# Eight ring places instead of nine, and twelve scale rows spread during the K and V projections

## What was changed

The scale rows of gate 0, gate 1 and up 1 (12 rows) are spread by TensorE behind the twelve blocks of K 0, K 1 and V 0, one row behind each block, through three free PSUM banks, and ScalarE copies them to SBUF, where they stay. Up 0 keeps the old way with four rows; gate 2, up 2, gate 3 and up 3 are copied by DMA, the last of them seeded from ScalarE's queue. The scale rows are loaded second of all transfers and split in high and low parts at once. The space comes from the ring, which has eight places, and from the two early copies. Left out of the diff are hunks that only drop the old place of the splitting and reorder the rows on the host.

```diff
@@ -44,7 +44,7 @@
 ZERO_WIDTH = FW + DM
 
 
-RAW_SLOTS = 9
+RAW_SLOTS = 8
 SPLIT_SLOTS = 6
 PIECE = 2
 
...
@@ -54,6 +54,7 @@
 
 
 SCALE_ROWS = 32
+SCALES_USED = 16
 SCALE_LO = 64
 SCALE_PARTS = SCALE_LO + SCALE_ROWS
 
...
@@ -128,13 +129,20 @@
         _p.scaled = _n
 GATE_UP_BLOCKS = 2 * KT
 DOWN_BLOCKS = FC * GATE_UP_BLOCKS
-COPIED_CHUNKS = [CHUNK[kind, j] for j in range(1, FC) for kind in ("gate", "up")][1:]
-EARLY_COPIES, MIDDLE_COPIES = 2, 3
+KEPT_CHUNKS = [CHUNK["gate", 0], CHUNK["gate", 1], CHUNK["up", 1]]
+SPREAD_CHUNKS = [CHUNK["up", 0]]
+COPIED_CHUNKS = [CHUNK[kind, j] for j in range(FC) for kind in ("gate", "up")
+                 if CHUNK[kind, j] not in KEPT_CHUNKS + SPREAD_CHUNKS]
+MIDDLE_COPIES = 3
+LATE_COPIES = len(COPIED_CHUNKS) - MIDDLE_COPIES
 
 SEED = 4
 
 
-SPREAD_ORDER = [n for n, (p, i) in enumerate(FFN_BLOCKS[:DOWN_BLOCKS]) if p.chunk not in COPIED_CHUNKS]
+SPREAD_ORDER = [n for n, (p, i) in enumerate(FFN_BLOCKS[:DOWN_BLOCKS]) if p.chunk in SPREAD_CHUNKS]
+KEPT_ORDER = [n for n, (p, i) in enumerate(FFN_BLOCKS[:DOWN_BLOCKS]) if p.chunk in KEPT_CHUNKS]
+KEPT_BANKS = (0, 2, 5)
+KEPT_AHEAD = 10
 DOWN_PARTS = (slice(0, FT // 2), slice(FT // 2, FT))
 
 SPLIT_PIECES = [p for p in PIECES if not p.whole]
...
@@ -173,7 +181,7 @@
         pick = sb(top, "pick", [SCALE_PARTS, SCALE_ROWS], F32R)
         zs = sb(top, "zs", [STACK_ROWS, ZERO_WIDTH], F32R)
         own = sb(top, "own", [STACK_ROWS, COLUMN_BLOCKS])
-        scale_early = sb(top, "scale_early", [P, EARLY_COPIES, KT, FW])
+        scale_kept = sb(top, "scale_kept", [P, len(KEPT_CHUNKS), KT, FW])
         sums_x = sb(top, "sums_x", [P, KT])
         stack_x = sb(top, "stack_x", [P, STACK_ROWS], F32R)
         sums_h = sb(top, "sums_h", [P, FT])
...
@@ -195,7 +203,7 @@
 
         with ExitStack() as a:
             ctx_in = sb(a, "ctx_in", [P, DM])
-            scales = sb(a, "scales", [SCALE_ROWS, FW])
+            scales = sb(a, "scales", [SCALES_USED, FW])
             cT = sb(a, "cT", [P, KT, SEQ])
             xnT = sb(a, "xnT", [P, KT, SEQ])
             angles = sb(a, "angles", [P, 2, HALF])
...
@@ -218,6 +226,7 @@
         with ExitStack() as f:
 
             scale_middle = sb(f, "scale_middle", [P, MIDDLE_COPIES, KT, FW])
+            scale_late = sb(f, "scale_late", [P, LATE_COPIES, KT, FW])
             scale_d = sb(f, "scale_d", [P, FT, DM])
             sg = sb(f, "sg", [P, 2, FW])
             stackT_x = sb(f, "stackT_x", [STACK_ROWS, COLUMN_BLOCKS, SEQ], F32R)
...
@@ -267,7 +276,15 @@
 
         def scale_copy(n):
 
-            return scale_early[:, n] if n < EARLY_COPIES else scale_middle[:, n - EARLY_COPIES]
+            return scale_middle[:, n] if n < MIDDLE_COPIES else scale_late[:, n - MIDDLE_COPIES]
+
+        def kept_scale(n):
+
+            return scale_kept[:, n // KT, n % KT, :]
+
+        def kept_bank(n):
+
+            return ps[:, KEPT_BANKS[n % len(KEPT_BANKS)], 0:FW]
 
         def scale_bank(b):
             return ps[:, SCALE_BANKS[SPREAD_ORDER.index(b) % SCALE_LEAD], 0:FFN_BLOCKS[b][0].chunk.width]
...
@@ -291,6 +308,7 @@
         s_own = sem("s_own")
         s_scales, s_scale_hi, s_scale_lo = sem("s_scales"), sem("s_scale_hi"), sem("s_scale_lo")
         s_pick, s_scale, s_squares = sem("s_pick"), sem("s_scale"), sem("s_squares")
+        s_blank, s_spread, s_kept = sem("s_blank"), sem("s_spread"), sem("s_kept")
         s_scale_d = [sem(f"s_scale_d{n}") for n in range(len(DOWN_PARTS))]
         s_copied = [sem(f"s_copied{n}") for n in range(len(COPIED_CHUNKS))]
         s_x1, s_stack_x, s_stackT_x, s_sx = sem("s_x1"), sem("s_stack_x"), sem("s_stackT_x"), sem("s_sx")
...
@@ -334,6 +352,12 @@
             o = CHUNK["o", o].pieces if 0 <= o < GROUPS else []
             return q, o
 
+        def seed_scale_copy(e, n):
+
+            rows = io["scale_rows"][n].rearrange("(k n) -> k n", k=KT)
+            e.dma_start(scale_copy(n)[0:P:SEED], rows.unsqueeze(0).broadcast_to([P // SEED, KT, FW])
+                        ).then_inc(s_copied[n], 16)
+
         def spread_scale_copy(e, n):
 
             e.wait_ge(s_copied[n], 16)
...
@@ -354,14 +378,6 @@
             def load_rows():
 
                 sp.dma_start(zero_rows[:, :, :], io["zero_rows"]).then_inc(s_rows, 16)
-                sp.dma_start(scales[:, :], io["scales"]).then_inc(s_scales, 16)
-
-            def seed_scale_copy(n):
-
-                rows = io["scale_rows"][n].rearrange("(k n) -> k n", k=KT)
-                sp.dma_start(scale_copy(n)[0:P:SEED], rows.unsqueeze(0).broadcast_to([P // SEED, KT, FW])
-                             ).then_inc(s_copied[n], 16)
-
 
             def wait_front():
 
...
@@ -378,6 +394,7 @@
 
 
             sp.dma_start(ctx_in[:, :], io["ctx"]).then_inc(s_ctx, 16)
+            sp.dma_start(scales[:, :], io["scales"]).then_inc(s_scales, 16)
             for c in CHUNKS:
                 if c is CHUNK["down", 0]:
 
...
@@ -404,16 +421,10 @@
                     sp.dma_start(mask_t[:, :], io["mask"]).then_inc(s_mask, 16)
                 if c is CHUNK["o", 3]:
                     load_rows()
-                if c is CHUNK["o", LAST]:
-                    seed_scale_copy(0)
-                    seed_scale_copy(1)
-                if c is CHUNK["gate", 1]:
-                    spread_scale_copy(sp, 0)
-                    spread_scale_copy(sp, 1)
-                if c is CHUNK["up", 1]:
+                if c is CHUNK["gate", 2]:
                     wait_front()
-                    for n in (2, 3, 4):
-                        seed_scale_copy(n)
+                    for n in range(MIDDLE_COPIES):
+                        seed_scale_copy(sp, n)
                 if c is CHUNK["down", 0]:
                     for n in range(len(DOWN_PARTS)):
                         seed_down_scales(n)
...
@@ -548,13 +559,24 @@
             def scale_hi():
 
                 act.wait_ge(s_scales, 16)
-                nc.scalar.copy(scale_hl[0:SCALE_ROWS, :], scales[:, :]).then_inc(s_scale_hi, 1)
+                act.wait_ge(s_blank, 1)
+                nc.scalar.copy(scale_hl[0:SCALES_USED, :], scales[:, :]).then_inc(s_scale_hi, 1)
+
+            def keep_scale(n):
+
+                act.wait_ge(s_spread, n + 1)
+                nc.scalar.copy(kept_scale(n), kept_bank(n)).then_inc(s_kept, 1)
 
             act.preload_act_table_set("natural_log_exp_and_others")
 
+            scale_hi()
             act.wait_ge(s_ctxT, 1)
             nc.scalar.copy(cT[:, :, :], ps[:, BANK_X, :].rearrange("p (t q) -> p t q", t=KT)).then_inc(s_c_sb, 1)
+            for n in range(KEPT_AHEAD):
+                keep_scale(n)
             seed_rstd(0)
+            for n in range(KEPT_AHEAD, len(KEPT_ORDER)):
+                keep_scale(n)
             keep_v(0)
             x_whole()
             x_hi()
...
@@ -608,9 +628,12 @@
 
 
             zero_point_hi_again()
-            spread_scale_copy(act, 2)
+            spread_scale_copy(act, 0)
 
             wait_projected(act, GROUPS - 1)
+            act.wait_ge(s_zlo, 1)
+            for n in range(MIDDLE_COPIES, len(COPIED_CHUNKS)):
+                seed_scale_copy(act, n)
             for n in range(len(HALVES)):
                 act.wait_ge(s_xT, 2 + n)
                 nc.scalar.copy(half_of(xT, n), x_half(n)).then_inc(s_x_sb, 1)
...
@@ -632,10 +655,11 @@
             silu(0)
             for n in range(2, COLUMN_BLOCKS):
                 own_stack(n)
-            spread_scale_copy(act, 3)
-            spread_scale_copy(act, 4)
+            spread_scale_copy(act, 1)
+            spread_scale_copy(act, 2)
             silu(1)
             keep_hT(0)
+            spread_scale_copy(act, 3)
             spread_down_scales(act, 0)
             silu(2)
             spread_down_scales(act, 1)
...
@@ -682,6 +706,9 @@
                 if b in SPREAD_ORDER:
                     dve.wait_ge(s_scale, SPREAD_ORDER.index(b) + 1)
                     factor = scale_bank(b)
+                elif b in KEPT_ORDER:
+                    dve.wait_ge(s_kept, KEPT_ORDER.index(b) + 1)
+                    factor = kept_scale(KEPT_ORDER.index(b))
                 elif b < DOWN_BLOCKS:
                     n = COPIED_CHUNKS.index(p.chunk)
                     dve.wait_ge(s_copied[n], 16 * SEED)
...
@@ -782,9 +809,10 @@
 
             def scales_lo():
 
-                low = slice(SCALE_LO, SCALE_PARTS)
+                low = slice(SCALE_LO, SCALE_LO + SCALES_USED)
+                dve.wait_ge(s_blank, 1)
                 dve.wait_ge(s_scale_hi, 1)
-                nc.vector.tensor_tensor(scale_hl[low, :], scales[:, :], scale_hl[0:SCALE_ROWS, :].bitcast(F32), ALU.subtract
+                nc.vector.tensor_tensor(scale_hl[low, :], scales[:, :], scale_hl[0:SCALES_USED, :].bitcast(F32), ALU.subtract
                                         ).then_inc(s_scale_lo, 1)
 
             def reciprocal(g):
...
@@ -806,7 +834,7 @@
                                                op0=ALU.mult, op1=ALU.subtract).then_inc(done, 1)
 
```

(37 more changed lines are left out.)

## The program it belongs to

```python
def _L0_xattn_ref(query, key, value, mask, wq, wk, wv, wo, curr_seq_pos):
    ...
    q = (query @ wq).reshape(bs, sq, N_Q_HEADS, D_K).transpose((0, 2, 1, 3))
    k = (key @ wk).reshape(bs, sk, N_KV_HEADS, 1, D_K)
    ...
    v = (value @ wv).reshape(bs, sk, N_KV_HEADS, 1, D_V)
    ...
    q = _apply_rope(q, curr_seq_pos)
    k = _apply_rope(k, curr_seq_pos)
    raw = jnp.einsum('bhqd,bhkd->bhqk', q, k) / scale
    masked = raw + mask[:bs, None, curr_seq_pos:curr_seq_pos + sq, :sk]
    attn = jax.nn.softmax(masked, axis=-1)
    out = jnp.einsum('bhqk,bhkd->bhqd', attn, v)
    out = out.transpose((0, 2, 1, 3)).reshape(bs, sq, N_Q_HEADS * D_V)
    return out @ wo

def _L0_ffn_ref(x, gate_w, gate_z, gate_s, up_w, up_z, up_s, down_w, down_z, down_s):
    GROUP_SIZE = 128
    def dequantize(imatrix, scales, zeros, group_size, out_dtype):
        rs = jnp.repeat(scales, group_size, axis=0)
        rz = jnp.repeat(zeros, group_size, axis=0)
        return ((imatrix.astype(rs.dtype) - rz.astype(rs.dtype)) * rs).astype(out_dtype)
    ...
    gate = jax.nn.silu(jnp.dot(x, gate_proj))
    up = jnp.dot(x, up_proj)
    return jnp.dot(gate * up, down_proj)

x = x + _L0_xattn_ref(_layernorm(x, axis=-1), ctx_4096, ctx_4096, mask_BxSxS2_ff0, wq, wk, wv, wo, 0)
x = x + _L0_ffn_ref(_layernorm(x, axis=-1), gate_w, gate_z, gate_s, up_w, up_z, up_s, down_w, down_z, down_s)
```

## Baseline

| | before |
|---|---|
| median of 3 runs (lowest, highest) | 143.79 us (142.92, 144.48) |
| profiled execution, its own time | 143.91 us |
| span of the profiled core (cores: 139.5 to 141.8) | 141.8 us |
| granted TensorE clock, all cores | 0.998 to 1.000 of full |
| TensorE busy | 135.9 us, 96% |
| VectorE busy | 101.4 us, 71% |
| ScalarE busy | 64.2 us, 45% |
| DMA moved, mean | 41.57 MB, 293 GB/s |
| DMA share of the span by queue, SyncE's and ScalarE's | 80.1%, 8.4% |
| DMA busy, 40 equal slices of the span | `4999999999999999999999999999999999950002` |

### Profiler output for the unedited kernel

The page is one execution under the profiler, slowest core; times in us unless marked ns, Lnnn a source line. Parts: engine busy times, 40 slices in busy tenths (PEclk is TensorE's granted clock), DMA queues, the critical chain, the costliest instruction groups (busy, mean ns, idle before and its releaser), DMA issues.

```text
span 141.8 us, 1749 instructions; the slowest of 8 cores (139.5 to 141.8 us)
## 1 busy us (share of the span) xinstructions
PE 135.9 (96%) x530; PEld 86.1 (61%) x530; DVE 101.4 (71%) x178; ACT 64.2 (45%) x148; POOL 34.4 (24%) x47
## 2 busy tenths in 40 slices
PE   5999999999999999999999999999999999979992
PEld 5834434566668677786778767585655554533481
DVE  3000249858896999996989948999688877189931
ACT  3100024343849997838199998807431103101100
POOL 1000000000143657574516677810000000000000
PEclk9999999999999999999999999999999999999999
DMA  4999999999999999999999999999999999950002
GB/s 106 195 305 313 323 318 314 341 332 329 333 322 337 305 321 318 257 309 407 313 302 296 314 418 397 305 298 400 324 272 356 426 332 423 426 242 19 0 0 74
DMA packets 13721, 41.57 MB, mean 293 GB/s; under 512 B 1616, under 2 KB 6256, under 8 KB 13456
## 3 DMA queue, kind: packets, MB, share of 16 engines
q1 hardware_dynamic: 12848, 36.52, 80.1%
q10 hardware_dynamic: 864, 4.95, 8.4%
HBM read 35.00 MB, written 0.26 MB: 249 GB/s over the span
## 4 chain that ended last, share of the span: by engine, by line
PE 53%; DMA 27%; SPq 6%; DVE 3%; POOLq 2%; issue 2%; POOL 2%; ACT 1%; ACTq 1%; DVEq 0%
PE ps L950 19%; DMA scale_d<-in_down_scales 12%; DMA raw<-in_wv 9%; PE ps L1014 6%; DMA scale_d<-scale_d 6%; PE ps L970 6%; PE ps L963 6%; SPq L402 6%; PE ps L976 6%; PE ps L1060 5%; PE ps L1078 4%; PE ps L1210 2%; POOLq L158 2%; DVE raw L692 2%; POOL w_lo L431 2%
## 5 line engine op out<-in xcount | busy, mean ns | idle before, releaser
L950 PE MATMUL ps<-raw,xT 128*128 128x448 f32 x64 | 26.2, 542 | 0.3 <-ACT sg L599 0.2
L470 ACT CAST w_hi<-raw 128x1024 fp32r<-128x1024 f32 x22 | 22.1, 1045 | 2.0 <-DMA raw<-in_wq 2.0
L443 POOL TENSOR_SCALAR probs<-probs,recip 128x128 f32<-128x128 f32 x32 | 14.0, 457 | 32.6 <-DVE recip L792 32.6
L669 DVE TENSOR_TENSOR w_lo<-raw,w_hi 128x1024 fp32r<-128x1024 f32 x14 | 18.8, 1343 | 3.6 <-ACT w_hi L470 3.5
L431 POOL TENSOR_TENSOR w_lo<-raw,w_hi 128x1024 fp32r<-128x1024 f32 x8 | 19.5, 2440 | 5.6 <-ACT w_hi L470 5.6
L950 PE MATMUL ps<-raw,xnT 128*128 128x512 f32 x40 | 18.5, 592 | 0.0
L950 PEld LDWEIGHTS ps<-raw,xT 128*128 128x128 f32 x64 | 11.9, 190 | 9.6 <-issue 7.6
L950 PE MATMUL ps<-raw,cT 128*128 128x512 f32 x32 | 14.5, 601 | 0.2 <-DMA raw<-in_wv 0.2
L500 ACT ACTIVATE probs<-probs,neg_max 128x128 f32<-128x128 f32 x32 | 12.5, 396 | 1.7 <-DVE neg_max L768 1.7
L976 PE MATMUL ps<-w_hi,o_hi 128*128 128x512 f32 x32 | 12.5, 473 | 0.2 <-ACT o_hi L515 0.2
L950 PEld LDWEIGHTS ps<-raw,xnT 128*128 128x128 f32 x40 | 7.5, 189 | 6.8 <-issue 5.3
(11 more groups left out here) (110 smaller groups left out, 215.2 us busy)
## 6 DMA issues: line engine op xcount, KB each, us to landing
raw<-in_wq SPq DMA_DIRECT2D x16, 512.0 KB, 17.7
raw<-in_wo SPq DMA_DIRECT2D x16, 512.0 KB, 19.6
raw<-in_gate_w SPq DMA_DIRECT2D x8, 448.0 KB, 15.4
raw<-in_up_w SPq DMA_DIRECT2D x8, 448.0 KB, 14.9
raw<-in_down_w SPq DMA_DIRECT2D x6, 512.0 KB, 20.4
scale_d<-scale_d ACTq DMA_DIRECT2D x6, 448.0 KB, 8.0
raw<-in_wk SPq DMA_DIRECT2D x4, 512.0 KB, 8.1
scale_middle<-scale_middle ACTq DMA_DIRECT2D x9, 224.0 KB, 8.3
```

Source lines behind the costliest of these rows:

```text
L443: nc.gpsimd.tensor_scalar(probs[:, g % 2, h, :], probs[:, g % 2, h, :], recip[:, g % 2, h:h + 1], 1.0, ALU.mult, ALU.mult).then_inc(s_norm, 1)
L470: nc.scalar.copy(split_of(w_hi, p), raw_of(p)).then_inc(s_hi, 1)
L669: nc.vector.tensor_tensor(split_of(w_lo, p), raw_of(p), split_of(w_hi, p).bitcast(F32), ALU.subtract).then_inc(s_lo, 1)
L950: last = nc.tensor.matmul(out, left[WHOLE][:, p.first + i, :], raw_of(p)[:, i, :], start=(start and i == 0), stop=(stop and i == p.blocks ...
```

## Forecast, written ahead of the run

TensorE and the DMA queues were both taken as full from 10 to 124 us. Products ending 0.5 us later, less 1.3 us of idle time, gave 0.8 us faster: 143.0 us, 8 times in 10 between 141.6 and 145.0 us.

## On the chip

Slower: a run takes 4.2% more time than it did.

The changed kernel takes 149.9 us (median of 6 runs, 149.39 to 150.23) against 144.01 us for the kernel before (median of 6, 142.92 to 146.18). The ratio, in which the 146.18 us do not count, is 1.0418, with a 95% interval from 1.0372 to 1.0463: slower by about 6 us. The profiled execution took 149.39 us, its slowest core 147.3 us.

The account below looks back on a forecast made before the run.

Parts of the forecast that it names:

- The spreads behind K and V: Start, TensorE: twelve spreads of about 0.20 us add 2.4 us; attention starts about 1.5 us later.
- waits for weights: Start: the wait for the V weights hides 0.6 us of the spreads, waits for first query weights perhaps 0.3 us.
- the DMA side: DMA queues: one copied chunk less saves 2.3 us at 390 GB/s; the scale load in front costs 0.4 us.
- The feed-forward products: Gate and up products: five spreads go, 1.0 us back; products end 0.5 us later, near 124.5 us.
- The end: Behind the products: TensorE idles 1.7 us in 13.3 us of work; 1.3 us of that counted as saved.
- The smaller DMA volume: DMA: 0.9 MB less of 41.57 MB; down scales near 122.5 us, so the last hidden tile follows at once.
- the 3.26 us wait: Kernel before: VectorE waits 3.26 us for down scales, forming the last hidden tile at 126.9 us, 3 us behind the products.
- The ring: Eight places: seeds of the middle copies and down scales issued 3 to 5 us later; named as a way to slower.
- The strongest route to slower: Late seeds: ScalarE waits, down scales land no earlier, only added start work is left: 145.5 us; no separate chance given.

## Afterwards

### Why the prediction was wrong

The forecast was 143.0 us, slightly faster. Measured were 149.9 us against 144.0 us, a ratio of 1.042 (1.037 to 1.046). The step that failed first is one to which the forecast gave no cost at all: the multiplication of gate 0's blocks by factors that now lie in SBUF.

**The main cause, which the forecast left out.** Moving gate 0's scale factors from PSUM to SBUF makes VectorE's early multiplications of gate 0 stand still while GpSimd subtracts. The same 128 x 448 multiplication took 0.60 to 0.62 us from PSUM and 2.78 to 2.81 us from SBUF with GpSimd at work, and 0.61 us from SBUF with GpSimd idle. They stand ahead of the low part of the last attention output, so TensorE waited 2.35 us there, and on seven of eight cores the granted clock fell to 0.50 (1.2 GHz) within this wait or up to 1.5 us behind it; the wait cost 2.2 us and the clock 1.4 us. With gate 0's factors put back in PSUM (up 0 kept in SBUF instead, all else as changed) the kernel took 145.1 us where the kernel before took 143.0 us, a ratio of 1.016 (1.012 to 1.020): 3.7 of the 6 us are this. The rest, 1.6%, is still a loss and not the forecast gain. With the factors left in SBUF and only the early multiplications moved behind that low part, the wait and the fall of the clock were gone, but TensorE waited 1.54 us behind the residual sum. The forecast took the multiplication as unchanged, because it does the same arithmetic on the same shape. The trace of before held the warning: VectorE's own subtraction of two SBUF operands took 1.23 us alone and 2.67 us when GpSimd's ran, while its multiplications from PSUM kept 0.6 us beside it. The Trainium skill, in "SBUF — State Buffer", section "Who interferes with whom", says that a VectorE instruction with two SBUF inputs contends with a GpSimd instruction that reads SBUF, and that one with at most one SBUF input outside the two-port modes does not; the traces agree, with 2.8 us and 0.6 us for the two cases.

**The spreads behind K and V: the cost was right, one part of the start was missing.** The forecast had 0.20 us each, 2.4 us in all, less 0.9 us hidden behind waits for weights: 1.5 us. A spread was 0.20 us, and from the first K product to the transposes of x the stage grew from 13.86 to 15.38 us in the median core: 1.5 us. With gate 0 in PSUM, taking the twelve spreads and their copies out gave back 1.76 us at the transposes (23.10 to 21.34 us). But attention began 2.4 us later, because the first K product came at 7.93 us and no longer at 7.06 us. It waits for the first K weights, and the load of the scale rows now goes out ahead of them; in the four other kernels measured with that load in front it came at 7.7 to 7.8 us, in the kernel before with a ring of eight at 6.9 us. The forecast had charged that load to the DMA side alone.

**The feed-forward products: right.** Five spreads gone were to give 1.0 us; the stage of the gate and up products went from 27.16 to 26.14 us.

**The end: wrong in sign.** The smaller DMA volume (0.94 MB less, as said) was to bring the down scales earlier, to about 122.5 us, and to save 1.3 us of idle time behind the products. Measured from the last gate or up product, the end came 1.03 us later (17.81 against 16.78 us). Two errors are in this step. First, the 3.26 us wait was read on the slowest core; in the median core of before the end already followed the products by 16.78 us, against 18.1 us on that one, so most cores had little to gain. The kernel before with a ring of eight shows how little: there the down scales did come earlier, the first down block was multiplied at 120.94 us and not at 122.56 us, and the end behind the products shortened by 0.2 us (16.78 to 16.56 us). Second, the smaller volume did not bring the down scales earlier. The copies that finish them are issued by ScalarE, in order, behind the first hidden transpose; the change puts the copies of the late chunk (up 3, the one seeded from ScalarE's queue) between. In the median core the down scales' copies left 1.85 us behind that transpose, where with the shorter ring alone they left at once. In the kernel before they left as late, 2.2 us behind it, for another reason, as ScalarE waited for the seeds to land. What is longer than before is their way: 9.9 us from issue to landing in the median core and not 8.5 us. So the first down multiplication began 0.55 us behind the start of the last gate or up product and no longer 0.6 us ahead of it. Why the copies took longer, although fewer bytes move in all, is open: that they stand right behind the late chunk's in ScalarE's queue is a reason that no run isolates.

**The ring: the named risk did not bring the loss.** The strongest route to slower was that eight places would delay the seeds of the copies. In the kernel before with eight places and nothing else the ratio was 1.002 (0.998 to 1.006), although the down-scale seeds were issued at 101.3 us and not at 97.7 us; they landed 7.4 to 9.0 us after their issue, and before 13.6 to 17.5 us after it. In the changed kernel with gate 0 in PSUM, issuing these seeds ahead of the first down weights took 0.5 us off (median span of single cores 141.3 and 141.8 us), so the delay has a small part in what is left. The DMA share of 0.3 to 0.4 behind 99 us in the changed kernel went with TensorE's stall, which kept gate 0's place from coming free: it was 0.7 or more in each slice there with gate 0 back in PSUM.

Of the 6.05 us by which the stages of the median core grew, 2.4 lie at the start, 3.65 between the transposes of x and the first gate product, where the stall is, 1.0 behind the products, and 1.0 was won in the products.

### What to carry to other kernels

Where an operand is moved from PSUM to SBUF (or a second SBUF operand is added) on VectorE, look in the timeline at what GpSimd does at that moment: here 0.6 us became 2.8 us, and the price was paid by whatever stood next in VectorE's order. Read a wait on all cores before counting it as a gain, since the page shows the slowest one, where the wait is longest. A copy that an engine issues in program order leaves no sooner than what stands before it: here 1.8 us behind the transpose it stands behind, because another chunk's copies were put between.

### What the runs showed of the hardware

- Two SBUF operands on VectorE beside a GpSimd subtraction: 2.78 to 2.81 us instead of 0.61 us, ending about 0.5 us after GpSimd's; GpSimd's own took 3.23 us instead of 2.50 us where VectorE's subtraction had begun 0.2 us earlier.
- TensorE's clock, granted at 1.00 up to there: at an idle gap of 2.30 to 2.36 us seven of eight cores were granted 0.50, from within the gap on or from up to 1.5 us behind it, six of them for 3.4 us and one for 6.8 us; the eighth, with the same gap, kept 1.00. In five further executions of the same kernel one or two cores in eight kept it. Where the gap was absent, no core of the profiled execution fell there.
- The two transfers that seed the down scales took 13.6 to 17.5 us from issue to landing on the eight cores with a ring of nine places, and 7.4 to 9.0 us with a ring of eight and nothing else changed, where they were issued 2.6 us later (medians).
